# Out projections of an axial transformer on 128 rows and tails of 64 rows, in one burst with queries and keys

### What is the reference?

```python
def block(h, p):
    x = _layer_norm(h, lts, ltb)
    h = h + _axial_attn(x, wq_t, wk_t, wv_t, wo_t, bot, 'time')    # over 32 frames
    x = _layer_norm(h, lss, lsb)
    h = h + _axial_attn(x, wq_s, wk_s, wv_s, wo_s, bos, 'space')   # over 64 places
    x = _layer_norm(h, l2s, l2b)
    ff = jax.nn.gelu(x @ w1 + bb1) @ w2 + bb2                      # 192 -> 768 -> 192
    return (h + ff, None)
# _axial_attn: softmax(q k^T / 4) v by head, then  a @ Wo + bo
```

### Which lines change?

The attention output is stored as 128 rows (eight heads) for every token and a tail of 64 rows (four heads), the tails of the two tiles in the two row halves of one 128-column block. The projection becomes one matmul of 128 rows and one of 64 for each tile. The bias rows go; GpSimd adds the biases to `h`. TensorE does both projections' main parts, queries and keys, and the tails in one run; banks are given out anew for that. In the time attention's product with the values, four column strips are written in turn instead of three. The exponentials of a few steps at the border of the two attentions move one step later on ScalarE, and weights of the projections and the MLP are loaded from ScalarE's queue, spread over six steps of the time attention.

```diff
+def pair_rows(t, p):
+    row = p * 2 * DH if p < 4 else t * QROWS + (p - 4) * 2 * DH
+    return slice(row, row + 2 * DH)
...
-        soon = not self.mlp and not (self.new_s and self.new.c >= 2)
+        soon = not (self.mlp and self.now_s) and not (self.new_s and self.new.c >= 2)
...
+        self.alone = self.closing and not self.old_s
...
+    def exp_behind(k):
+        return GROUPS - 3 <= k < GROUPS + 2
...
# SyncE: one load of the attention output becomes three
-                sp.dma_start(ostage[g.u][0:CH, :, :], ot_all[0:CH, :, bass.ds(g.n * GTOK, GTOK)])\
-                  .then_inc(s_ostage[g.u], 16)
+                tokens = ot_all[:, :, bass.ds(g.n * GTOK, GTOK)]
+                sp.dma_start(ostage[g.u][:, 0:GTOK], tokens[:, 0, :]).then_inc(s_ostage[g.u], 16)
+                for t in range(GT):
+                    sp.dma_start(ostage[g.u][half(t), GTOK:GTOK + P], tokens[half(0), 1, t * P:(t + 1) * P])\
+                      .then_inc(s_ostage[g.u], 16)
...
# TensorE
-                for c in range(2):
-                    for j in range(3):
-                        p = 3 * c + j
+                for s in range(SSEQ):
+                    for p in range(PAIRS):
                         pair = 2 * quad_at(t, p // 2) + p % 2
-                        o = ps[32 * j:32 * j + 32, O_SPACE + c * P:O_SPACE + (c + 1) * P]
-                        for s in range(SSEQ):
-                            mm = pe.matmul(o[:, s * L:(s + 1) * L], vs[g.u][:, t, s, p, :],
-                                           pts[:, pair, s * L:(s + 1) * L], start=True, stop=True)
+                        at = O_SPACE + (p // 4) * P + s * L
+                        mm = pe.matmul(ps[pair_rows(t, p), at:at + L], vs[g.u][:, t, s, p, :],
+                                       pts[:, pair, s * L:(s + 1) * L], start=True, stop=True)
...
-                for t in range(GT):
-                    for c in range(2):
-                        for e in range(2):
-                            for j in range(3):
-                                p = 3 * c + j
-                                o = ps[32 * j:32 * j + 32, (O0 + t) * BANK + c * P:(O0 + t) * BANK + (c + 1) * P]
+                for four in ([(0, p) for p in range(4)], [(1, p) for p in range(4)],
+                             [(t, p) for t in range(GT) for p in (4, 5)]):
+                    for e in range(2):
+                        for t, p in four:
+                            at = (O0 + t) * BANK + (p // 4) * P
+                            o = ps[pair_rows(t, p), at:at + P]
...
-            def out_projection(kind, g, src, dst):
-                for t in range(GT):
-                    for c in range(2):
-                        rows = CH + 1 - c
-                        mm = pe.matmul(bank(dst, t * D, (t + 1) * D), src[0:rows, c, t * P:(t + 1) * P],
-                                       wo[kind][0:rows, c, :], start=(c == 0), stop=(c == 1))
+            def proj_bank(kind, t):
+                at = D if kind == "t" else 0
+                return bank(Y0 + t, at, at + D)
+            def proj_main(kind, g, fresh):
+                if kind == "t":
+                    pe.wait_ge(s_wb, (g.l + 1) * (16 * WB_DMAS))
+                    pe.wait_ge(s_ostage[g.u], (g.l * (GROUPS // 2) + g.half + 1) * (16 * STAGE_DMAS))
...
+                else:
+                    pe.wait_ge(o_cp, g.tile(GT - 1) + 1)
+                    if g.c != 0:
+                        pe.wait_ge(gelu_done, g.N)
...
+                src = (ostage if kind == "t" else os_)[g.u]
+                for t in range(GT):
+                    pe.matmul(proj_bank(kind, t), src[:, t * P:(t + 1) * P], wo[kind][:, :], start=fresh, stop=False,
+                              skip_group_check=True)
+            def proj_tail(kind, g):
...
+                for t in range(GT):
+                    mm = pe.matmul(proj_bank(kind, t), src[half(t), GTOK:GTOK + P], wo_tail[kind][half(t), :],
+                                   start=False, stop=True, skip_group_check=True)
...
             def step(s):
-                if s.mlp:
-                    out_projection_space(s.mlp)
+                with_rows = s.mlp and not s.alone
                 if s.prev_proj:
-                    turn_space(s.prev_proj)
+                    turn_space(s.prev_proj, s.now)
                 if s.old_s and s.mlp:
                     turn_weights(s.old, 0, s.end_row)
+                if with_rows:
+                    proj_main("s", s.mlp, True)
+                if s.proj:
+                    proj_main("t", s.proj, not with_rows)
                 if s.new:
                     qk_main(s.new)
...
+                if s.proj:
+                    proj_tail("t", s.proj)
+                if with_rows:
+                    proj_tail("s", s.mlp)
+                if s.new:
                     qk_tail(s.new)
...
-                if s.proj and s.mlp:
-                    out_projection_time(s.proj)
...
# ScalarE
-                o = ps[0:CH, O_SPACE:O_SPACE + 2 * P].rearrange("p (c q) -> p c q", c=2)
-                act.copy(os_[g.u][0:CH, :, t * P:(t + 1) * P], o).then_inc(o_cp, 1)
+                act.copy(os_[g.u][:, t * P:(t + 1) * P], ps[:, O_SPACE:O_SPACE + P])
+                act.copy(os_[g.u][half(t), GTOK:GTOK + P], ps[half(t), O_SPACE + P:O_SPACE + 2 * P]).then_inc(o_cp, 1)
...
+                if s.old_t and s.exp_behind(s.k - 1):
+                    exp(s.old, 0, 2)
+                if s.old_s and s.exp_behind(s.k - 1):
+                    exp(s.old, 1, 1)
...
# GpSimd
+            def out_bias(kind, g):
+                if kind == "t":
+                    pool.wait_ge(xnd["t"], (g.l + 1) * GROUPS)
+                    pool.wait_ge(s_wb, (g.l + 1) * (16 * WB_DMAS))
+                else:
+                    pool.wait_ge(xnd["s"], g.N + 1)
+                r = h[:, bass.ds(g.n * GT, GT), :]
+                pool.tensor_tensor(r, r, bo[kind][:, :].rearrange("p (o d) -> p o d", o=1).to_broadcast([P, GT, D]),
+                                   ALU.add).then_inc(bo_done[kind], 1)
```

More of the change, by code:

```diff
@@ L201, in build @@
         x3 = sb("x3", [P, GTOK + P])
-        ostage = [sb(f"ostage{u}", [P, 2, GTOK]) for u in range(2)]
-        os_ = [sb(f"os{u}", [P, 2, GTOK]) for u in range(2)]
+        ostage = [sb(f"ostage{u}", [P, GTOK + P]) for u in range(2)]
+        os_ = [sb(f"os{u}", [P, GTOK + P]) for u in range(2)]
         gt = [sb(f"gt{u}", [P, MT, GTOK]) for u in range(2)]
@@ L232, in build @@
         wv_tail = {k: sb(f"wv_tail_{k}", [P, D]) for k in "ts"}
-        wo = {k: sb(f"wo_{k}", [P, 2, D]) for k in "ts"}
+        wo = {k: sb(f"wo_{k}", [P, D]) for k in "ts"}
+        wo_tail = {k: sb(f"wo_tail_{k}", [P, D]) for k in "ts"}
+        bo = {k: sb(f"bo_{k}", [P, D]) for k in "ts"}
         w1 = sb("w1", [P, FFW])
@@ L295, in build @@
         b2_done = sem("mlp_bias_added")
+        bo_done = {k: sem(f"out_bias_{k}_added") for k in "ts"}
         s_xres, s_fin, s_out = sem("input_reloaded"), sem("result_ready"), sem("out_written")
         QKV_DMAS = 8
-        WT_DMAS, WB_DMAS, WM_DMAS = QKV_DMAS, QKV_DMAS + 4, 4
+        WT_DMAS, WB_DMAS, WM_DMAS = QKV_DMAS, QKV_DMAS + 6, 4
         STAGE_DMAS = 3
@@ L330, in load_qkv, with set_apart @@
             load_split(queue, v, l, wv[kind], wv_tail[kind], 0, 0, D, done)
+        def set_apart(queue, g, seqs):
+            queue.wait_ge(ptc_done, g.N + 1)
+            apart(queue)
+            if g.has(1):
+                queue.wait_ge(av_mm, g.tile(0))
+            else:
+                queue.wait_ge(s_const, 2)
+            apart(queue)
+            for s in seqs:
+                rows = slice(s * T, (s + 1) * T)
+                queue.dma_start(ptt[rows, s, :], pr[g.u][1][rows, :]).then_inc(s_ptt, 16)
         def opening_bank(c):
@@ L359, in _, with load_weights @@
                 sp.dma_start(b1[:, :, :], w["b1"].rearrange("l (m p) -> p l m", p=P)).then_inc(s_b1, 16)
[L361 to L376, removed]
+            def load_weights(s):
+                if s.now_s and s.now.c == 2:
                     l = s.now.l
@@ L388, in load_next_layer @@
                     load_qkv(sp, "s", l, s_wb)
[L389 to L407, removed]
             load_qkv(sp, "t", 0, s_wt)
             load_qkv(sp, "s", 0, s_wb)
[L411 to L414, removed]
             def stage_time(g):
@@ L526, in turn_end_alone, with turn_mlp, turn_space @@
                 turn("t", g, Y0)
-            def turn_mlp(g):
+            def turn_mlp(g, new, closing):
                 pe.wait_ge(xnd["2"], g.N + 1)
-                turn("2", g, Y0)
-            def turn_space(g):
+                if not new:
+                    pe.wait_ge(v_cp, LAYERS * LAYER_ATT)
+                else:
+                    pe.wait_ge(v_cp if closing else qk_cp, new.att + 1)
+                turn("2", g, X1)
+            def turn_space(g, now):
                 pe.wait_ge(xnd["s"], g.N + 1)
-                turn("s", g, Y1)
```

(136 more changed lines are left out.)

59 lines of the change are left out of this document (29 added, 30 removed).

### Where does the old version spend its time?

One profiled execution on the slowest core, in us unless ns is written; L12 is line 12 of the kernel. 1 busy time (PEld: TensorE's weight loads), 2 busy tenths in 40 slices (PEclk: granted clock), 3 DMA queues, 4 the chain that ended last, 5 costly groups with the idle time before them and its releaser, 6 DMA issues.

```text
span 2005.8 us, 57925 instructions
## 1 busy us (share of the span) xinstructions
PE 1806.5 (90%) x22080; PEld 1577.5 (79%) x22080; DVE 1235.2 (62%) x2536; ACT 1263.9 (63%) x3140; POOL 723.4 (36%) x1373
## 2 busy tenths in 40 slices
PE   5688899999878889999978889999987888999997
PEld 3577688988767679898967767998887776888886
DVE  4656667776435666777634566777653566676752
ACT  2455577777545567787744556878764555777772
POOL 4566223232236532323225633233222662232320
PEclk9799999999889999999989999999998999999999
DMA  5133100000023300000103320000001323000100
GB/s 119 32 85 81 45 9 13 10 6 19 14 71 88 79 24 9 14 9 2 28 17 95 93 53 13 10 10 10 6 24 41 101 74 94 9 14 9 41 13 17
DMA packets 82802, 75.46 MB, mean 38 GB/s; under 512 B 21072, under 2 KB 73304, under 8 KB 82520
## 3 DMA queue, kind: packets, MB, share of 16 engines
q1 hardware_dynamic: 82520, 71.65, 13.5%
HBM read 18.13 MB, written 3.15 MB: 11 GB/s over the span
## 4 chain that ended last, share of the span: by engine, by line
PE 71%; DVE 7%; ACT 7%; issue 5%; POOL 4%; DMA 4%; SPq 3%; ACTq 0%; DVEq 0%; POOLq 0%
PE ps L718 13%; PE ps L700 9%; PE ps L662 8%; PE ps L600 6%; PE ps L550 6%; PE ps L706 5%; PE ps L621 4%; PE ps L556 4%; PE ps L635 3%; PE ps L654 3%; SPq L452 3%; PE ps L569 3%; PE ps L497 2%; DMA ptt<-p 2%; POOL kbd L1248 2%
## 5 line engine op out<-in xcount | busy, mean ns | idle before, releaser
L1248 POOL TENSOR_SCALAR kbd<-k,mask 128x256 f32<-128x256 f32 (+1 forms) x1024 | 413.2, 425 | 286.5 <-ACT q L1071 286.4
L718 PE MATMUL ps<-w,gt 128*128 128x192 f32 x1536 | 273.7, 336 | 6.8 <-ACT ot_all L1111 4.7
L718 PEld LDWEIGHTS ps<-w,gt 128*128 128x128 f32 x1536 | 255.0, 194 | 13.6 <-ACT ot_all L1111 5.5
L892 DVE TENSOR_TENSOR h<-h,ps 128x384 f32<-128x384 f32 x192 | 105.7, 551 | 256.9 <-PE ps L718 177.1
L927 DVE TENSOR_REDUCE sm<-p 128x12 f32<-128x768 f32 (+1 forms) x192 | 182.4, 950 | 129.3 <-ACT p L1095 129.1
L908 DVE TENSOR_REDUCE mx<-ps 128x12 f32<-128x768 f32 (+1 forms) x192 | 181.8, 947 | 118.1 <-PE ps L600 117.6
L1095 ACT ACTIVATE p<-p 128x768 f32<-128x768 f32 x192 | 156.4, 839 | 113.0 <-DVE p L919 112.1
L1239 POOL TENSOR_TENSOR rstd_t<-ve_t,mhalf 128x2 f32<-128x2 f32 x64 | 44.9, 702 | 505.0 <-DVE ve_t L863 505.0
L700 PEld LDWEIGHTS ps<-x,w 128*128 128x128 f32 x1536 | 180.9, 196 | 38.4 <-ACT x L1055 34.6
L700 PE MATMUL ps<-x,w 128*128 128x128 f32 x1536 | 193.3, 284 | 13.3 <-ACT x L1055 13.3
L600 PE MATMUL ps<-kbd,q 64*32 64x128 f32 (+1 forms) x4608 | 201.4, 316 | 4.1 <-DVE p L919 3.5
(11 more groups left out here) (98 smaller groups left out, 3545.9 us busy)
## 6 DMA issues: line engine op xcount, KB each, us to landing
ptt<-p SPq DMA_DIRECT2D x256, 96.0 KB
ostage<-ot_all SPq DMA_DIRECT2D x64, 192.0 KB, 2.6
stage<-xt_all SPq DMA_DIRECT2D x64, 128.0 KB, 2.0
stage<-xt_all SPq DMA_DIRECT2D x128, 32.0 KB, 1.9
h<-in_x SPq DMA_DIRECT2D x8, 384.0 KB, 6.1
xt_all<-in_x SPq DMA_DIRECT2D x1, 3072.0 KB, 12.5
out<-h SPq DMA_DIRECT2D x16, 192.0 KB, 2.0
w<-in_L_conv_W SPq DMA_DIRECT2D x4, 576.0 KB
```

Source lines behind the costliest of these rows:

```text
L718: mm = pe.matmul(bank(O0, t * D, (t + 1) * D), gt[g.u][:, m, t * P:(t + 1) * P], w2[:, m, :], start=(m == 0), stop=(m == MT - 1))
L1248: ins = pool.tensor_scalar(kb[:, j, :], k[:, :], mask[:, j:j + 1], 0.0, ALU.mult, ALU.add)
```

### How long did it take before?

| | before |
|---|---|
| median of 3 runs | 2010.52 us (2001.14 to 2015.61) |
| profiled execution: time, span | 2007.53 us, 2005.8 us |
| TensorE busy, matmul | 1806.5 us (90%), 22080 instructions |
| TensorE busy, weight load | 1577.5 us (79%) |
| VectorE, ScalarE, GpSimd busy | 1235.2 us (62%), 1263.9 us (63%), 723.4 us (36%) |
| chain that ended last | PE 71%, DVE 7%, ACT 7%, issue 5%, POOL 4%, DMA 4%, SyncE's queue 3% |
| mean granted TensorE clock | 0.965 of full speed |

### What happened to the run time?

New time over old: 1.1026, so slower.

The changed kernel took 2212.6 us (2198.33 to 2226.13) against 2007.33 us for the kernel before on the same chip: a ratio of 1.1026, 95% interval 1.0987 to 1.1064, so 205 us slower by the medians. The forecast was 1938 us.

What follows compares the result with a forecast made beforehand. The prediction took TensorE to bound the kernel: 2010 us less 36 for projections, 22 for the product with the values and 20 for waits, plus 6 given back, made 1938 us, between 1885 and 1992 us.

Steps and rivals of the forecast that it cites:

- TensorE bounds the kernel, so less matmul time comes off the end: Whole kernel: TensorE busy for 90% of the span and all of it mid-layer, so less matmul time should shorten the end.
- Less matmul time for the projections: Out projections: 4 instructions on 128 rows and 4 on 64 replace 8; 0.23 to 0.34 us times 128, about 36 us saved.
- The product with the values goes from three column strips to four: Time attention's product with the values: 16 rounds become 12, 44 us saved if rounds set the time; 22 us counted.
- the halving: Time attention's product with the values: half of 44 us counted, as two instructions seemed to run at once, not three.
- Waits: batching takes off 20 us: TensorE's waits at the projections: batching them with queries and keys and moving buffers takes off about 20 us.
- ScalarE's extra copies and GpSimd's additions are mostly hidden: Given back: ScalarE's second copies and more small DMAs, 6 us; GpSimd's 128 bias additions, 127 us, mostly hidden.
- The strongest way to end slower: Joined burst: waits for ScalarE's attention output copy and GpSimd's bias stall TensorE over 1 us in 128 steps, about 2050 us.
- The chance given to a slower kernel: Whole kernel: slower by over 1% was given 0.06, within 1% 0.11, faster by over 1% 0.83.

### Why was the prediction wrong?

**The main cause.** TensorE's busy time didn't grow (1806.5 to 1814.7 us); its idle time went from 199 to 402 us. About half of the loss of 205 us has one cause: the space projection now ends behind the queries' and keys' main matmuls, so the residual, the statistics, the inverse root and the normalisation of the MLP's input, 3.9 us one behind the other, start too late, and TensorE waits 1.8 us in each of some 60 steps before it can turn (transpose) that input (113 us in all; 5 us before). The same instructions with only the tails moved ahead of queries and keys took 2110.3 us instead of 2212.6 us. The time projection also left the place between the residual and the turn of the MLP's input, where it had covered 1.4 us of that chain.

**The other causes.** Loading the projection and MLP weights in steps 5 to 10 of the time attention slowed the transfers of the turned weights: put back to their old places alone the kernel took 2168.27 us, 44 us less. That run also put the loads back on SyncE's queue, so the place and the queue aren't told apart. Both moves together took 2074.83 us, 138 us less where 102 and 44 us add up to 146 us. To these, VectorE normalising the space attention's rows behind the row maximum and subtraction again, with the exponentials in their own step, took another 31 us off, to 2043.84 us. So of 205 us, 102, 36 and 31 us are shown by runs in that order. The exponentials in their own step alone, in the changed kernel, gave nothing (2210.55 us).

**What stays open.** The last kernel is still 1.9% above the one before although its projections and its product with the values are shorter. Its trace still has waits of 20.9 us for the residual of the MLP ahead of turning the weights, 30.6 us for ScalarE's copy of the queries ahead of making the values (13.1 us in the kernel before), 22.2 us for the same copy ahead of turning the MLP's input, 26.3 us for the staged input of queries and keys (10.7 us before), and 33.6 us for the subtraction ahead of turning the space attention's rows. No run took these away. The code makes TensorE wait for the subtraction before it turns these rows, as it writes them to the bank of the scores; that another bank would win the time back wasn't run.

**The steps of the prediction.**

- *TensorE bounds the kernel, so less matmul time comes off the end.* This is the step that failed. In the middle of a layer TensorE was 100% busy, but that says nothing on how much slack the chains beside it had. Before, the residual of the space projection started at 801.98 us in a step and `xn` was ready at 805.45 us, while TensorE came to turn it at 807.71 us: 2.3 us of slack. TensorE was free for the turn 5.7 us behind the start of the residual; after the change it is free 2.2 us behind it (942.41 to 944.6 us), 3.5 us less, 1.2 us more than the slack. The rest of the 1.8 us is mostly that the chain itself took 3.9 instead of 3.5 us. The order of the burst and the durations before would have told most of this. Residual and normalisation before:

```profile
801.98 0.55 DVE L892 TENSOR_TENSOR h<-h,ps 128x384 f32<-128x384 f32 x1
...
804.78 0.67 DVE L876 TENSOR_SCALAR xn<-h,mv,rstd 128x192 f32<-128x192 f32 x2 [0.30 <-POOL rstd L1239]
```

- *Less matmul time for the projections, 36 us.* Right in the step looked at: two of them went from 2.71 to 2.05 us, 0.66 us times 64 steps, an estimate of 42 us.
- *The product with the values goes from three column strips to four: 22 us of at most 44, as only two instructions seem to run at once.* The size was about right, by luck; the reading was wrong. At the full clock 48 instructions went from 1.95 to 1.52 us, 0.43 us times 64 groups, an estimate of 28 us. The 2.75 us that the forecast used lay behind a wait of 4.2 us, where the mean granted clock was 0.66 (705 to 708 us). At the full clock an instruction took 41 ns with three strips and 32 ns with four, a third and a quarter of the 125 ns of one of the queries' and keys' instructions of 128 columns (12 in 1.50 us). So three ran at once, then four, and rounds set the time: 16 of 0.122 us, then 12 of 0.127 us. The duration was too long and the halving had no ground, and the two errors nearly cancelled. Before and after:

```profile
606.15 1.95 PE L654 MATMUL ps<-ptt,vt 128*32 128x128 f32 x48 [0.91 <-DMA ptt<-p]
```

```profile
670.24 1.52 PE L644 MATMUL ps<-ptt,vt 128*32 128x128 f32 x48 [0.70 <-DMA ptt<-p]
```

- *Waits: batching takes off 20 us.* Wrong in sign. The waits at the projections did fall, from 40.8 to 17.3 us, but 108 us of waiting came in at the turn of the MLP's input (5.0 to 113.3 us). Both projections now end at the end of the burst, and the chain that waits for the space's pays.
- *ScalarE's extra copies and GpSimd's additions are mostly hidden.* For GpSimd this was right: with the 128 additions left out the kernel took 2210.7 us, the same. ScalarE's busy time grew by 35 us (1263.9 to 1299.1 us); a kernel without the second copies wasn't run.
- *The strongest way to end slower: every step stalls by over 1 us, 2050 us.* This had the size of the stall and the right place in the work, the residual behind the burst, but blamed the copy of the attention output and the bias additions, expected it in 128 steps where it came in some 60, and left out the other two causes. The chance given to a slower kernel was 0.06.

**Why the two projections end together.** TensorE writes the time projection's tails and then the space's. Both projections of a tile lie in one PSUM bank now, the space's in columns 0 to 191 and the time's in 192 to 383. The Trainium skill says in PSUM — Partial Sum Buffer, PSUM bank collisions raise a hardware error, that two engines must not touch one bank and quadrant of partitions at once, whatever the columns. No run here shows such a collision. By that rule VectorE can't read the space projection while TensorE still writes the time projection beside it, so the space projection alone at the head of the step would need a bank of its own or another wait; this wasn't tried.

**Clock.** The mean granted clock went 0.965 before, 0.930 after, 0.953 with the tails moved, 0.959 with all three moves. Work that didn't change got longer with it: the 768 transposes of weights went from 106.2 to 121.9 us of busy time. They took 110.1 us with the tails moved. That hides most of the estimated 70 us of saved matmul time in TensorE's busy total: 1806.5 less 70 us, times 0.965/0.930, is an estimate of 1802 us, and 1814.7 us were measured. Three steps with the MLP in the changed kernel took 25.25, 23.54 and 22.24 us at a granted clock of 0.86, 0.93 and 1.00 (the number behind the busy times), so part of the window at the lower level of 1.2 GHz in the first two. Part of the loss in this stage is thus the clock's, beside the waits:

```profile
296.83:322.08 25.25, 23.17 (x219) 20.72 (x217) 14.94 (x34) 15.10 (x38) 8.60 (x15) 0.86 0.03 9
836.88:860.42 23.54, 21.46 (x219) 18.42 (x217) 14.95 (x34) 16.04 (x39) 8.71 (x15) 0.93 0.03 10
949.39:971.63 22.24, 19.94 (x218) 17.62 (x216) 15.31 (x35) 16.29 (x39) 8.30 (x15) 1.00 0.04 11
```

### What carries over to other kernels?

A matmul engine at 100% is only as good as the slack of the chains that leave it and come back: before reordering, measure from the timeline, for each product moved, when its consumer chain ends and when TensorE needs it, and compare that with how far the product moves and how much work between the two goes away. Put the product with the longest chain behind it early in a burst. A bank that it doesn't share with a product written later may be needed for that; no run here tried one. A load moved to another engine's queue can still delay the transfers beside it; look in the timeline for a place where nothing waits for a transfer.

### What did the runs show of the hardware?

VectorE's normalisation of two tiles of 192 columns took 1.04 us instead of 0.67 us when GpSimd's spreading of the keys began at the same moment (both at 945.22 us in the changed kernel). The median of one went from 378 ns before to 536 ns after, and was 378 ns again with the tails moved, where the normalisation ended before GpSimd began:

```profile
L876 DVE TENSOR_SCALAR xn<-h,mv,rstd x128: 367/378/1534, 239.7 to 1987.0; 128x192 f32<-128x192 f32 x128
```

```profile
L882 DVE TENSOR_SCALAR xn<-h,mv,rstd x128: 373/536/1527, 269.0 to 2194.5; 128x192 f32<-128x192 f32 x128
```

```profile
L881 DVE TENSOR_SCALAR xn<-h,mv,rstd x128: 371/378/1527, 268.0 to 2080.8; 128x192 f32<-128x192 f32 x128
```

The columns behind the count are the shortest, median and longest time in ns, before, after, and with the tails moved. So the late chain also ran slower, by about 0.4 us, when it met GpSimd. No run took GpSimd's spreading of the keys away, but one took its 128 bias additions away, beside which the space attention's rows are normalised (from 951.92 us in the changed kernel, an addition from 951.82 us). Their median was 373 ns in the kernel before, 521 ns in the changed kernel, and 373 ns again without the additions, while that of the MLP's input, which meets the spreading, stayed at 537 ns. The changed kernel with and without the additions:

```profile
L882 DVE TENSOR_SCALAR xn_s<-h,mv_s,rstd_s x128: 366/521/1787, 194.3 to 2095.2; 128x192 f32<-128x192 f32 x128
```

```profile
L882 DVE TENSOR_SCALAR xn_s<-h,mv_s,rstd_s x128: 369/373/624, 189.9 to 2086.7; 128x192 f32<-128x192 f32 x128
```

So GpSimd's work beside it does slow this instruction of VectorE; the time without the additions was the same (2210.7 us), so this slowing did not set it.
